# Reordering the first block of a gated feed-forward kernel on TensorE

## What was changed

- TensorE, block 0: both pieces of k = 0 for tiles 0 and 1, then the second cond matmul, then k = 0 for tiles 2 and 3, then k = 1 for tiles 0 and 1, then k = 1 for tiles 2 and 3. Before, the second cond matmul stood behind the very first products, and tiles 2 and 3 came after both k of tiles 0 and 1.
- Warm-up: the two small matmuls on `unit` come ahead of the five long matmuls on zeros and not behind them, and one short one (128 columns) is added.
- Loads: x columns of k = 0, tiles 2 and 3, are loaded by GpSimd's queue; those of k = 1 for all four tiles are one load on SyncE's queue.
- ScalarE makes the high part of x for tiles 2 and 3 of each k directly behind the weights' high part of that k; VectorE makes the low part likewise, and copies the scale after the weights' low part.

```diff
--- before.py
+++ after.py
@@ -32,7 +32,7 @@
 
 FP16_BIAS = 1536.0
 ROUND_FP16 = ROUND + 0x6600
-WARM_LONG, WARM_LAST = 5, 2
+WARM_LONG, WARM_SHORT, WARM_LAST = 5, 1, 2
 RSQRT_SEED = float(0x5F3759DF)
 RSQRT_STEPS = 3
 
@@ -140,7 +140,7 @@
         up_first_loaded = [sem(f"up_first_loaded{n}") for n in range(len(FIRST_PIECES))]
         up_loaded = [sem(f"up_loaded{n}") for n in range(1, UP_BLOCKS)]
         down_loaded = sem("down_loaded")
-        xt_first_loaded = [sem(f"xt_first_loaded{k}") for k in range(K)]
+        xt_first_loaded = [sem(f"xt_first_loaded{row}") for row in range(ROWS)]
         xt_loaded = sem("xt_loaded")
         x_loaded = sem("x_loaded")
         stored = sem("stored")
@@ -173,6 +173,7 @@
         xs_hi_ready = sem("xs_hi_ready")
         xs_first_ready = sem("xs_first_ready")
         xs_second_ready = sem("xs_second_ready")
+        xs_second_lo_ready = sem("xs_second_lo_ready")
         xs_ready = sem("xs_ready")
 
         gate_ready = sem("gate_ready")
@@ -331,8 +332,7 @@
 
             for k in range(K):
                 sp.dma_start(cond_norm_sb[:, COND_FIRST[k]], cond_norm_t[:, COND_FIRST[k]]).then_inc(cond_loaded[k], 16)
-            sp.dma_start(xt_sb[:, 0, 1, 0:TOK], x_cols[0, :, 1, 0:TOK]).then_inc(xt_first_loaded[1], 16)
-            sp.dma_start(xt_sb[:, 0, :, TOK:body_tokens], x_cols[0, :, :, TOK:body_tokens]).then_inc(xt_loaded, 16)
+            sp.dma_start(xt_sb[:, 0, 1, :], x_cols[0, :, 1, :]).then_inc(xt_loaded, 16)
             sp.dma_start(up_sb[:, 1, :, :], up_t[:, 1, :, :]).then_inc(up_loaded[0], 16)
             sp.dma_start(x_sb[:, 0:ROWS, :, :], x_rows[0:ROWS].rearrange("b p j d -> p b j d")).then_inc(x_loaded, 16)
             sp.dma_start(up_sb[:, 3, :, :], up_t[:, 3, :, :]).then_inc(up_loaded[2], 16)
@@ -385,6 +385,7 @@
             nc.gpsimd.memset(round_bias[:, :], ROUND).then_inc(bias_ready, 1)
             nc.gpsimd.memset(last_round_bias[:, :], ROUND_FP16).then_inc(bias_ready, 1)
             nc.gpsimd.memset(unit[:, :], 1.0).then_inc(unit_ready, 1)
+            pool.dma_start(xt_sb[:, 0, 0, TOK:body_tokens], x_cols[0, :, 0, TOK:body_tokens]).then_inc(xt_first_loaded[1], 16)
             nc.gpsimd.memset(ones[:, :], 1.0).then_inc(ones_ready, 1)
             nc.gpsimd.memset(ident[:, :], 0.0).then_inc(ident_zero, 1)
             pool.wait_ge(ident_zero, 1)
@@ -442,24 +443,25 @@
 
                 for n, (k, columns) in enumerate(FIRST_PIECES):
 
+                    if k == 1:
+                        scale_product(1)
+                        pe.wait_ge(xs_second_ready, 1)
+                        sums((2, 3), 0, 0, xs_hi, up_hi, True, False)
+                        sums((2, 3), 0, 0, xs_hi, up_lo, False, False)
+                        pe.wait_ge(xs_second_lo_ready, 1)
+                        sums((2, 3), 0, 0, xs_lo, up_hi, False, False)
                     pe.wait_ge(xs_hi_ready, k + 1)
                     pe.wait_ge(up_hi_ready, n + 1)
                     sums((0, 1), 0, k, xs_hi, up_hi, n == 0, False, columns)
-                    if n == 0:
-                        scale_product(1)
                     pe.wait_ge(xs_first_ready, k + 1)
                     sums((0, 1), 0, k, xs_lo, up_hi, False, False, columns)
                     pe.wait_ge(up_lo_ready, n + 1)
                     sums((0, 1), 0, k, xs_hi, up_lo, False, k == K - 1, columns)
-                for k in range(K):
-                    pe.wait_ge(xs_second_ready, k + 1)
-                    sums((2, 3), 0, k, xs_hi, up_hi, k == 0, False)
-                    sums((2, 3), 0, k, xs_hi, up_lo, False, False)
-                    if k < K - 1:
-                        pe.wait_ge(xs_first_ready, K + 1)
-                    else:
-                        pe.wait_ge(xs_ready, 1)
-                    sums((2, 3), 0, k, xs_lo, up_hi, False, k == K - 1)
+                pe.wait_ge(xs_second_ready, K)
+                sums((2, 3), 0, 1, xs_hi, up_hi, False, False)
+                sums((2, 3), 0, 1, xs_hi, up_lo, False, False)
+                pe.wait_ge(xs_ready, 1)
+                sums((2, 3), 0, 1, xs_lo, up_hi, False, True)
                 pe.wait_ge(scale_ready, K)
                 for j in range(TILES):
                     sums_of((j,), 1)
@@ -556,12 +558,12 @@
                     else:
                         val_half(i, j, 1)
 
-            pe.wait_ge(warm_ready, 1)
-            warm_up(WARM_LONG, BLOCK)
             pe.wait_ge(unit_ready, 1)
             for k in range(K):
                 nc.tensor.matmul(scale_ps[k][:, 0:batches], unit[:, :], unit[:, 0:batches], start=True, stop=False)
-
+            pe.wait_ge(warm_ready, 1)
+            warm_up(WARM_LONG, BLOCK)
+            warm_up(WARM_SHORT, P)
             scale_product(0)
             warm_up(1, BLOCK)
             warm_up(WARM_LAST, P)
@@ -706,12 +708,12 @@
                 nc.scalar.activation(up_hi[:, 0, k, columns], up_sb[:, 0, k, columns], ACT.Copy).then_inc(up_hi_ready, 1)
                 if n == EXTRA:
                     act.dma_start(up_sb[:, 2, :, :], up_t[:, 2, :, :]).then_inc(up_loaded[1], 16)
-
-            act.wait_ge(scale_ready, K)
-            act.wait_ge(xt_loaded, 16)
-            for k in range(K):
-                nc.scalar.activation(xs_hi[:, 1, k, :], xt_sb[:, 0, k, TOK:body_tokens], ACT.Copy,
-                                     scale=scale_sb[:, k, 1:2]).then_inc(xs_second_ready, 1)
+                if n >= EXTRA:
+                    act.wait_ge(scale_ready, k + 1)
+                    act.wait_ge(xt_first_loaded[1] if k == 0 else xt_loaded, 16)
+                    nc.scalar.activation(xs_hi[:, 1, k, :], xt_sb[:, 0, k, TOK:body_tokens], ACT.Copy,
+                                         scale=scale_sb[:, k, 1:2]).then_inc(xs_second_ready, 1)
+
             high_parts(1)
             act.wait_ge(x_loaded, 16)
             for j in range(TILES):
@@ -761,22 +763,23 @@
             def first_scaled_parts(k):
 
                 dve.wait_ge(scale_ps_ready, k + 1)
-                dve.wait_ge(xt_first_loaded[k], 16)
+                dve.wait_ge(xt_first_loaded[0] if k == 0 else xt_loaded, 16)
                 xt, scale = xt_sb[:, 0, k, 0:TOK], scale_ps[k][:, 0:1]
                 nc.vector.tensor_scalar(xs_hi[:, 0, k, :], xt, scale, None, ALU.mult).then_inc(xs_hi_ready, 1)
                 dve.wait_ge(xs_hi_ready, k + 1)
                 nc.vector.scalar_tensor_tensor(xs_lo[:, 0, k, :], xt, scale, xs_hi[:, 0, k, :].bitcast(F32),
                                                ALU.mult, ALU.subtract).then_inc(xs_first_ready, 1)
+
+            def keep_scale(k):
                 nc.vector.tensor_copy(scale_sb[:, k, :], scale_ps[k][:, 0:batches]).then_inc(scale_ready, 1)
 
-            def second_low_parts():
-
-                for k in range(K):
-                    dve.wait_ge(xs_second_ready, k + 1)
-                    nc.vector.scalar_tensor_tensor(xs_lo[:, 1, k, :], xt_sb[:, 0, k, TOK:body_tokens],
-                                                   scale_sb[:, k, 1:2], xs_hi[:, 1, k, :].bitcast(F32),
-                                                   ALU.mult, ALU.subtract)\
-                        .then_inc(xs_first_ready if k < K - 1 else xs_ready, 1)
+            def second_low_part(k):
+
+                dve.wait_ge(xs_second_ready, k + 1)
+                nc.vector.scalar_tensor_tensor(xs_lo[:, 1, k, :], xt_sb[:, 0, k, TOK:body_tokens],
+                                               scale_sb[:, k, 1:2], xs_hi[:, 1, k, :].bitcast(F32),
+                                               ALU.mult, ALU.subtract)\
+                    .then_inc(xs_second_lo_ready if k < K - 1 else xs_ready, 1)
 
             def first_rsqrt():
 
@@ -1004,7 +1007,10 @@
                 dve.wait_ge(up_hi_ready, n + 1)
                 nc.vector.tensor_tensor(up_lo[:, 0, k, columns], up_sb[:, 0, k, columns],
                                         up_hi[:, 0, k, columns].bitcast(F32), ALU.subtract).then_inc(up_lo_ready, 1)
-            second_low_parts()
+                if columns.start == 0:
+                    keep_scale(k)
+                if columns.stop == BLOCK:
+                    second_low_part(k)
             low_parts(1)
             first_rsqrt()
             low_parts(2)
```

## The program it belongs to

```python
def _L0_cond_ref(x, cond, norm_w, up_w, down_w):      # x (16,256,256), cond (16,64)
    scale = cond @ norm_w.T + 1.0
    ms = jnp.mean(x * x, axis=-1, keepdims=True)
    h = x * (scale[:, None, :] * jax.lax.rsqrt(ms + EPS))
    u = h @ up_w.T                                     # up_w (2048,256)
    val, gate = jnp.split(u, 2, axis=-1)
    h = val * jax.nn.gelu(gate, approximate=False)
    hq = h + jax.lax.stop_gradient(act_quant(h) - h)   # 8 bits a row
    wq = down_w + jax.lax.stop_gradient(weight_quant(down_w) - down_w)   # -1, 0, 1 times a scale
    y = hq @ wq.T                                      # down_w (256,1024)
    return y + x
```

## The kernel as it stood

| | |
|---|---|
| device time, median of 3 runs | 216.69 us (216.36 to 216.77) |
| device time of the profiled execution | 216.1 us |
| its span | 214.3 us |
| PE (TensorE) busy | 210.4 us (98%) |
| DVE (VectorE) busy | 177.8 us (83%) |
| ACT (ScalarE) busy | 144.3 us (67%) |
| POOL (GpSimd) busy | 24.3 us (11%) |
| granted clock of TensorE, whole span | 1.00 |
| PE in 40 slices, tenths | 7999999999999999999999999999999999999994 |

### One profiled run, no edit

How to read it: one execution, slowest core, us unless ns; L and a number is a source line. 1 busy time by engine, 2 the same in 40 slices (tenths; PEclk the granted TensorE clock), 3 DMA queues, 4 the chain that set the end, 5 groups by cost and what they waited for, 6 DMA issues and landing times.

```text
span 214.3 us, 4156 instructions
## 1 busy us (share of the span) xinstructions
PE 210.4 (98%) x1068; PEld 173.0 (81%) x1068; DVE 177.8 (83%) x388; ACT 144.3 (67%) x208; POOL 24.3 (11%) x122
## 2 busy tenths in 40 slices
PE   7999999999999999999999999999999999999994
PEld 3888888888788888888888888888888888878884
DVE  2569999999898939989599877979779795998884
ACT  3485999998657956369475694667753696745631
POOL 1000231002300040001400023000410005000000
PEclk9999999999999999999999999999999999999999
DMA  4984003966498541964448544795229653254564
GB/s 138 363 328 165 2 0 88 277 154 123 98 266 176 118 125 56 262 153 126 96 123 206 146 128 85 241 197 148 61 46 283 149 146 87 72 86 131 175 125 163
DMA packets 75197, 31.69 MB, mean 148 GB/s; under 512 B 64560, under 2 KB 65968, under 8 KB 75056
## 3 DMA queue, kind: packets, MB, share of 16 engines
q1 hardware_dynamic: 74464, 30.36, 53.5%
q10 hardware_dynamic: 720, 1.18, 1.6%
HBM read 19.47 MB, written 12.06 MB: 147 GB/s over the span
## 4 chain that ended last, share of the span: by engine, by line
PE 98%; DVE 0%; issue 0%
PE gate_ps L483 34%; PE val_ps L483 34%; PE y_ps L510 7%; PE gate_ps L429 4%; PE y_ps L429 3%; PE val_ps L429 3%; PE setup_ps L510 2%; PE spare_ps L510 2%; PE setup_ps L483 2%; PE y_ps L416 1%; PE spare_ps L483 1%; PE spare_ps L429 1%; PE setup_ps L429 1%; PE val_ps L596 0%; PE val_ps L581 0%; PE y_ps L421 0%
## 5 line engine op out<-in xcount | busy, mean ns | idle before, releaser
L614 ACT ACTIVATE gelu<-gate_ps,rs 128x512 f32<-128x512 f32 x58 | 38.7, 676 | 32.1 <-PE gate_ps L483 29.7
L812 DVE TENSOR_TENSOR h<-val_ps,gelu 128x512 f32<-128x512 f32 x57 | 38.8, 681 | 18.1 <-PE val_ps L483 13.3
L623 ACT ACTIVATE h_round<-h,round_bias,quant 128x1024 f32<-128x1024 f32 x28 | 34.9, 1246 | 19.9 <-DVE quant L865 19.8
L483 PE MATMUL val_ps<-up_hi,xs_hi 128*128 128x512 f32 (+1 forms) x108 | 42.7, 395 | 0.0
L483 PE MATMUL gate_ps<-up_hi,xs_hi 128*128 128x512 f32 x108 | 42.0, 389 | 0.0
L483 PE MATMUL gate_ps<-up_lo,xs_hi 128*128 128x512 f32 x108 | 42.0, 389 | 0.0
L483 PE MATMUL gate_ps<-up_hi,xs_lo 128*128 128x512 f32 x108 | 42.0, 389 | 0.0
L483 PE MATMUL val_ps<-up_hi,xs_lo 128*128 128x512 f32 (+1 forms) x108 | 41.9, 388 | 0.0
L483 PE MATMUL val_ps<-up_lo,xs_hi 128*128 128x512 f32 (+1 forms) x108 | 41.9, 388 | 0.0
L633 ACT ACTIVATE h_int<-h_round 128x1024 bf16<-128x1024 f32 x30 | 41.0, 1367 | 0.9
L879 DVE STREAM_TRANSPOSE h_blocks<-h_int 128x512 int32<-128x512 int32 x30 | 33.3, 1111 | 1.3 <-ACT h_int L633 0.9
(11 more groups left out here) (146 smaller groups left out, 253.3 us busy)
## 6 DMA issues: line engine op xcount, KB each, us to landing
block_rows<-h_blocks SPq DMA_DIRECT2D x30, 256.0 KB, 2.1
h_q<-block_rows SPq DMA_DIRECT2D x120, 64.0 KB, 2.7
x_sb<-x_rows SPq DMA_DIRECT2D x8, 512.0 KB, 3.9
xt_sb<-x_cols SPq DMA_DIRECT2D x7, 512.0 KB, 4.9
y_rows<-x_sb SPq DMA_DIRECT2D x14, 256.0 KB, 2.3
up_sb<-up_t SPq DMA_DIRECT2D x2, 512.0 KB, 8.0
down_sb<-down_t SPq DMA_DIRECT2D x1, 1024.0 KB, 5.6
up_sb<-up_t ACTq DMA_DIRECT2D x1, 512.0 KB, 8.8
```

The lines of the kernel that those rows point to most:

```text
L483: mm = nc.tensor.matmul(out[:, 0:columns.stop - columns.start], x_part, up_part[:, n, k, columns], start=(m == 0), stop=(m == len(every) - 1))
L614: nc.scalar.activation(gelu[:, gelu_slot(i, j, c), :], pair(i, j, c)[0][:, :], ACT.Gelu, scale=rs[:, j:j + 1]).then_inc(gelu_ready, 1)
L623: nc.scalar.activation(h_round[:, slot, :], h_of(i, j)[:, 0:FF], ACT.Identity, scale=quant[:, j:j + 1], bias=bias[:, :])\
L812: nc.vector.tensor_tensor(rows[:, columns], pair(i, j, c)[1][:, :], gelu[:, gelu_slot(i, j, c), :], ALU.mult)\
```

## A guess before measuring

TensorE was taken as the bound, busy 98% of the span; 1 to 1.5 us from an earlier clock and 0.2 us from a closed gap were mostly cut off, so 216.69 less 0.4 gave 216.3 us, between 215.6 and 217.1 us.

## Timing with the edit

The edit hardly moved the run time (+0.39%).

The changed kernel took 217.57 us (median of 22 runs, 215.43 to 218.56), the kernel before 216.35 us (median of 22 runs, 215.76 to 217.03). The ratio is 1.0039, 95% interval 1.0022 to 1.0057: slower by 0.4%. The medians are further apart, 1.22 us or 0.56%, than the means (217.20 and 216.34 us), because the median of the changed kernel falls into the upper one of two heaps. The runs of the kernel before lie in one heap 1.3 us wide. Those of the changed kernel lie in two: 9 runs from 215.43 to 216.69 us, 13 runs from 217.48 to 218.56 us. The profiled execution (218.31 us, span 216.5 us) is one of the upper 13. The upper heap is not all of one kind: in 3 of its 13 runs (217.48, 217.56 and 217.59 us) the mean granted clock is 0.992, in the other 10 it is 1.000, as in the profiled one.

What follows compares the result with a forecast made beforehand.

Steps and rivals of the forecast that it cites:

- The loads fit: At the kernel's start: the moved x loads come in time, as the later x columns are wanted only after 7 us.
- The stretch from 4.1 us on is dense, and the clock rises 2 to 3 us sooner: TensorE, first block: without the early cond matmul, full clock comes near 6.5 to 7.5 us, giving 1 to 1.5 us.
- Most of this doesn't reach the end: At the down weights' sum: TensorE, 1.5 us early, waits there for all but 0.3 to 0.5 us.
- The slack of 0.31 us: Kernel before: ScalarE ends the down weights' sum at 26.12 us, TensorE's weight load for its product starts at 26.43 us.
- the 0.3 to 0.5 us of the forecast: The part of TensorE's 1.5 us lead said to pass the down weights' sum and be kept to the end.
- The sum, 216.69 less 0.4 us: Whole kernel: the forecast time, 216.69 us less a gain of 0.4 us, so 216.3 us.
- The strongest way to the other side: First block: cond matmul at 7.3 us breaks the busy stretch, clock rises near 11.5 us, 0.9 us lost less 0.3: 217.3 us.
- the 0.18 that slower was given: Whole kernel: the chance given to the change being slower by over 0.2%.

## Looking back

### Why the prediction was wrong

**The main cause.** The change's way of loading the x columns makes the first weight pieces late. The 128 KB of the later x columns go out on GpSimd's queue at 1.36 us, and SyncE, with one load less to issue, sends its first 512 KB of weights at 2.65 us instead of 3.33 us; the right half of the k = 0 weights, on ScalarE's queue, then comes late. ScalarE converts it at 6.32 us in the changed kernel, and between 5.70 and 9.25 us in all six profiled kernels that load in this way; in the four that don't, it does so between 4.5 and 5.1 us. In the new order TensorE has nothing to do in that time. It stands for 0.51 us, and the cond matmul follows 1.5 us later. 13 of 22 executions lie in a heap about 2 us above the other 9; in the profiled one of them the pace stays at half until 13.5 us, against 9.7 us in the kernel before. With that one load moved to SyncE's queue and everything else of the change kept, the kernel took 216.29 us beside 216.31 us of the kernel before, and none of 12 runs lay above 217.4 us. With the x loads of the change alone, put into the kernel before, it took 218.45 us beside 216.27 us. Which part of the new loads holds up the weights, the third queue or SyncE's earlier 512 KB, isn't shown: moving the load back to SyncE's queue also put those 512 KB back to 3.11 us. That the second matters is likely, as the kernel with a single cond load, which kept the load on GpSimd's queue and sent the 512 KB at 2.01 us, converted the piece at 9.25 us.

**What the cond matmul adds.** With it back behind the first products the loss went too (216.34 us, 1 of 12 runs above 217.4 us), although the weights were just as late, since it fills most of their hole. With an unread copy at the new place the upper runs came back (8 of 12, median 217.67 us). In the kernel before, where the weights are on time, such a copy cost 0.75 us, 0.2 us more than its own length, with an interval of 0.4 to 1.2 us. So with tiles 2 and 3 in their new place the loss of the changed kernel went away when either the weights were on time or the cond matmul stood at its old place. How the two work together stays open: with the unread copy TensorE stood only about 0.2 us for the late piece, and most runs were slow all the same. Larger holes are enough by themselves, too. With the x loads of before in the new order the weights were on time but the x columns of tiles 2 and 3 were not; TensorE waited 1.52 us for them, and the kernel took 217.57 us. In the old order of tiles the late loads lose by themselves (218.45 us): TensorE waited 0.51 us for the second cond load and 0.46 us for the late k = 1 weights, and nothing of tiles 2 and 3 stood ready to be done ahead of them. That the pause and the cond matmul put the clock off is read from cadences in single profiled executions; how often each does so is known only by the spread of the run times.

**"The loads fit."** This step failed. It asked when the later x columns are wanted and not whom their transfer holds up. The columns did come in time; the weights and the second cond load paid. In the 7 us from the start, by the transfers' own records, the cond load for k = 1 took 3.1 us to land before and 4.3 us after, the 128 KB weight pieces 3.1 and 3.7 us in the median, the 256 KB piece 5.1 and 7.2 us. With the one x load on SyncE's queue these were 2.8, 2.8 and 4.8 us again. The Trainium skill, "DMA: Bandwidth & Descriptors", section "Queues, rings and completion order", says that each DMA engine goes round between the queues that have work for it; by that rule a third busy queue takes its share from the other two. The landing times of this case agree, but they would rise as well by SyncE's 512 KB starting sooner, so they don't prove it.

**"The stretch from 4.1 us on is dense, and the clock rises 2 to 3 us sooner."** Wrong for most executions, right for some. Full pace came near 7 us in a run of 215.81 us of the changed kernel with only the warm-up put back, and near 5 us with the x columns on SyncE's queue; it came near 13.5 us in the profiled run of the changed kernel. Up to 4.7 us TensorE did the same at the same times in the last two, so the early rise near 5 us owes nothing to the loads. In three of the 13 upper runs of the changed kernel the mean granted clock was 0.992 and not 1.000, which fits a rise that came early and was lost again for some 3 us (an estimate from a trace with the same mean, where the clock was at 0.50 from 9.87 to 13.10 us). A single forecast for the clock was the mistake: what the change moves is the odds of two outcomes. The Trainium skill, "TensorE: Matmul & The Clock Gate", section "Part 1: The HAM clock gate", warns that the number of matmuls at the low clock differs from run to run of one kernel; the two heaps agree.

**"Most of this doesn't reach the end."** This step, that a lead of TensorE is cut off where it waits for ScalarE's sum of the down weights, held, and it is why the early rise can't make up for the late one. With the x columns on SyncE's queue, TensorE begins block 1 at 11.92 us, 1.13 us ahead of the kernel before, and then:

```profile
26.23 0.19 ACT L665 ACTIVATION_READ_ACCUMULATOR down_round<-down_sb 128x1 f32 x1
...
26.56 0.35 PE L478 MATMUL gate_ps<-down_sum,ones 128*128 128x1 f32 x2 [0.89 <-ACT down_round L665]
...
29.59 0.39 PE L485 MATMUL gate_ps<-up_hi,xs_hi 128*128 128x512 f32 x1
```

It waits 0.89 us for ScalarE's sum of the down weights, and the second body begins at 29.59 us instead of 29.63 us: 0.04 us of 1.13 us is left. The slack of 0.31 us read from the kernel before wasn't there: ScalarE ended the sum at 26.42 us, 0.30 us later than in the kernel before. In the run of 215.81 us with the old warm-up, where ScalarE ended it at 26.15 us, 0.27 us of 0.58 us was left at that point (29.36 us), and the span was 214.0 us instead of 214.3 us. So the 0.3 to 0.5 us of the forecast is an upper bound that later work of ScalarE can eat up. The 9 lower runs of the changed kernel have a median of 215.91 us, 0.44 us below the kernel before, but that picks out its luckiest runs.

**The sum, 216.69 less 0.4 us.** Its base was the median of three runs. Over 22 runs the kernel before took 216.35 us, so 216.3 us was in fact the time of no gain at all; that the kernel with the load moved to SyncE's queue took just that (216.29 us) is luck.

**"The strongest way to the other side."** It had half of the mechanism and, by luck, nearly the time (217.3 us against 217.57 us): a cond matmul at 7.3 us that breaks the stretch. The runs show that such a break alone cost 0.75 us in the kernel before and nothing in the new order with the weights on time (216.29 us); the late weights ahead of it, which the sentence doesn't have, belong to it. It should have carried more than the 0.18 that slower was given, because a lag passes through to the end in full (2.20 us at 15 us, 2.20 us at 28 us) and a lead doesn't.

### What to carry to other kernels

Ahead of a change at a kernel's start, ask of every load that is added or moved which other transfer it delays, and look up what waits for that one; here 128 KB on a third queue, and a 512 KB load that moved up by 0.68 us as a side effect, cost more than the new order could give. Where an engine runs at the limit and its inputs come from engines that have slack of their own, a lead is cut off at the first tight hand-over while a lag goes through, so a change that makes TensorE early in some runs and late in others can lose on average even if both are equally likely. An odd job such as a small matmul is best left where the engine would wait anyway.

### What was not expected of the hardware

- In these records the granted clock tells only of what comes after the first change in it. The kernel before and the changed one show 1.00 from the start, while the products run at 0.425 us for 512 columns; only after a long pause, in the kernel with the old loads, does the column show 0.50 (9.87 to 13.10 us), with the same cadence as at the start (products 0.43 us apart). The cadence has to be read as well.
- Full pace was lost 0.8 us after a wait of 1.52 us on TensorE had ended, in the one trace that shows such a loss, and it took until 13.1 us to come back.
- Executions of the changed kernel fell into two heaps 2 us apart, 9 against 13, while those of the kernel before stayed within 1.3 us.
